# Second attention: the values of a pair as one block behind the second score unit, and one VectorE transpose for both heads of a unit

### What does this kernel compute?

```python
scores = jnp.einsum('bhqd,bhkd->bhqk', Q, K) / math.sqrt(HEAD_DIM)
scores = scores + mask[None, None]
m = jnp.max(scores, axis=-1, keepdims=True)
z = jnp.exp(scores - m)
S = z / (jnp.sum(z, axis=-1, keepdims=True) + ghost.reshape(1, -1, 1, 1))
A = jnp.einsum('bhqk,bhkd->bhqd', S, V)
A = A.transpose(0, 2, 1, 3).reshape(b, s, NHEAD * HEAD_DIM)
return A @ Wo_w.T + Wo_b
```

### Which lines change?

On TensorE, the products of pair n - 3 with the values were issued in two halves, key tiles 0 and 1 behind the second score unit of pair n, tiles 2 and 3 behind the third. Now all four stand behind the second. On VectorE, the two heads of a unit were transposed by two instructions; now one instruction covers both, and raises the same semaphore by two when it ends.

```diff
@@ step_b(n) of TensorE @@
                 if n >= 3:
-                    times_values_b(n - 3, (0, 1))
+                    all_values(n - 3)
 
                 scores(n, 2)
-                if n >= 3:
-                    times_values_b(n - 3, (2, 3))
                 if p in VALUE_STEPS:
@@ turn_squares(n, i) of VectorE @@
                 dve.wait_ge(c.s_exp, UNITS_OF_PAIR * n + 2 * i + 2)
                 if i == 0:
                     wait(dve, blocks_in(n), BLOCKS_IN * (n // 2))
-                for a in range(2):
-                    to = squares(n).rearrange("p g (a s q) -> p a s g q", a=2, s=SLOTS)[:, a, bass.ds(i, i + 1, step=3), :, :]
-                    dve.transpose(to, p_rows(i)[:, a, :].rearrange("p (k g q) -> p k g q", g=QUADS, q=SQ))\
-                       .then_inc(c.squares_ok, 1)
+                to = squares(n).rearrange("p g (a s q) -> p a s g q", a=2, s=SLOTS)[:, :, bass.ds(i, i + 1, step=3), :, :]
+                dve.transpose(to, p_rows(i).rearrange("p a (k g q) -> p a k g q", g=QUADS, q=SQ))\
+                   .then_inc(c.squares_ok, 2)
```

### What did one profiled run look like?

The page is one execution under the profiler, slowest core; times in us unless marked ns, Lnnn a source line. Parts: engine busy times, 40 slices in busy tenths (PEclk is TensorE's granted clock), DMA queues, the critical chain, the costliest instruction groups (busy, mean ns, idle before and its releaser), DMA issues. The chain is left out here.

```text
span 615.7 us, 11503 instructions
## 1 busy us (share of the span) xinstructions
PE 554.0 (90%) x3528; PEld 308.3 (50%) x3528; DVE 518.3 (84%) x1375; ACT 403.4 (66%) x1000; POOL 313.0 (51%) x342
## 2 busy tenths in 40 slices
PE   3799999999999899778999999999999999998763
PEld 2343343443444434455556666575655666655542
DVE  4768888989888885599999999999999899999423
ACT  2138888878888776555677676776676766757411
POOL 5654868446344442210765356655366743538440
PEclk9659999999999999897999999999999999999987
DMA  7100000000000000046666667576676676766810
GB/s 249 68 2 0 2 1 1 2 0 1 2 1 2 2 1 1 2 105 165 175 168 168 182 161 202 132 195 160 181 181 163 163 178 177 189 165 173 201 43 17
DMA packets 32782, 61.21 MB, mean 99 GB/s; under 512 B 9425, under 2 KB 15825, under 8 KB 32593
## 3 DMA queue, kind: packets, MB, share of 16 engines
q1 hardware_dynamic: 25808, 46.34, 30.0%
q10 hardware_dynamic: 6912, 14.14, 7.5%
HBM read 4.87 MB, written 1.05 MB: 10 GB/s over the span
## 5 line engine op out<-in xcount | busy, mean ns | idle before, releaser
L1043 DVE TENSOR_REDUCE neg_max<-ps 128x1 f32<-128x512 f32 x256 | 162.7, 685 | 24.6 <-PE ps L698 21.6
L1303 ACT ACTIVATE probs<-ps 128x512 f32<-128x512 f32 x256 | 141.4, 614 | 35.8 <-PE ps L705 35.6
L1367 ACT ACTIVATE probs<-ps,neg_max_b 128x128 f32<-128x128 f32 (+3 forms) x256 | 133.1, 532 | 28.7 <-DVE neg_max_b L1124 27.7
L1135 DVE STREAM_TRANSPOSE probs<-probs 128x128 f32<-128x128 f32 (+3 forms) x256 | 115.0, 487 | 6.7 <-ACT probs L1367 6.2
L1124 DVE CUSTOM_DVE_ANT_0 ps<-ps,causal_mask 128x128 f32<-128x128 f32 (+3 forms) x256 | 117.7, 501 | 3.4 <-PE ps L820 3.2
L820 PE MATMUL ps<-stack 64*128 64x128 f32 (+3 forms) x768 | 94.2, 351 | 6.8 <-ACT probs L1367 6.2
L698 PE MATMUL ps<-stack,q_stack 32*128 32x512 f32 x256 | 77.9, 524 | 9.4 <-DVE neg_max L1043 7.7
L820 PEld LDWEIGHTS ps<-stack 64*128 64x128 f32 x768 | 57.9, 187 | 55.1 <-ACT probs L1367 39.6
L705 PE MATMUL ps<-q_stack,stack 32*128 32x512 f32 x256 | 76.2, 501 | 1.2 <-DVE xn_lo L1079 1.2
L728 PE MATMUL ps<-probs,v_a 128*32 128x512 f32 x512 | 69.8, 617 | 4.4 <-ACT probs L1303 3.2
L698 PEld LDWEIGHTS ps<-stack,q_stack 32*128 32x128 f32 x256 | 29.5, 192 | 83.1 <-DVE neg_max L1043 62.6
(11 more groups left out here) (148 smaller groups left out, 964.2 us busy)
## 6 DMA issues: line engine op xcount, KB each, us to landing
probs<-probs SPq DMA_DIRECT2D x260, 104.0 KB, 2.6
q_stack<-probs SPq DMA_DIRECT2D x120, 104.0 KB, 2.6
probs<-probs ACTq DMA_DIRECT2D x92, 104.0 KB, 2.8
q_stack<-probs ACTq DMA_DIRECT2D x40, 104.0 KB, 2.8
v_b<-in_wb SPq DMA_DIRECT2D x1, 1536.0 KB, 7.9
x_res<-in_x SPq DMA_DIRECT2D x4, 256.0 KB, 4.2
out<-x_res SPq DMA_DIRECT2D x4, 256.0 KB, 2.4
bvb<-in_bvb SPq DMA_DIRECT2D x1, 512.0 KB, 6.6
```

Source lines behind the costliest of these rows:

```text
L1043: dve.tensor_reduce(c.neg_max[:, s % 2, j + a, qt:qt + 1], ps[:, n_bank(("N", s, i, a)), :], AX_X, ALU.max, negate=True).then_inc(c.n_free, 1)
L1135: dve.transpose(to, p_rows(i)[:, a, :].rearrange("p (k g q) -> p k g q", g=QUADS, q=SQ))\
L1303: act.activation(probs(j + a, kt), ps[:, t_bank(("T", n, a)), :], ACT.Exp, scale=SCALE_A)\
L1367: act.activation(p_rows(i)[:, a, :], ps[:, 2 * (i % 2) + a, 0:w], ACT.Exp, scale=-1.0, bias=c.neg_max_b[:, h, i:i + 1], accum_out=c.sum_b[ ...
```

### How fast was the old version?

| | |
|---|---|
| median of 3 runs | 619.58 us (617.13 to 626.25) |
| profiled execution: its time, its span | 617.54 us, 615.7 us |
| TensorE matmul (PE) busy | 554.0 us, 90% |
| VectorE (DVE) busy | 518.3 us, 84% |
| ScalarE (ACT) busy | 403.4 us, 66% |
| GpSimd (POOL) busy | 313.0 us, 51% |
| transposes of the squares, L1135 | 256 instructions, 115.0 us busy, 487 ns mean |
| values of the second attention, L854 (128x512 group, four forms) | 352 instructions, 58.0 us busy |

### What happened to the run time?

The kernel now needs 1.0% less time.

| | before | changed |
|---|---|---|
| median of 20 runs each | 620.21 us (617.13 to 627.88) | 612.56 us (610.77 to 620.95) |
| ratio to the kernel before | 1 | 0.990, 95% interval 0.9881 to 0.9919 |
| span of the profiled execution | 615.7 us | 611.1 us |
| VectorE busy | 518.3 us | 510.8 us |
| first to last start of the transposes | 260.9 to 576.4 us | 262.1 to 571.2 us |

The kernel became 1.0% faster. Some executions are slower whatever the kernel, and the ratio leaves them out, so it can differ from the quotient of two medians. The two medians differ by 7.65 us. In the two profiled executions the loop of the second attention, from its first transpose to its last, went from 315.5 to 309.1 us, so the gain lies there.

What follows compares the result with a forecast made beforehand. The prediction took VectorE to bound the second attention. Shorter transposes save 9.6 us, of which 9 count after waits, and the values' move stays hidden: 619.58 - 9 = 610.5 us, range 603.5 to 617.5.

Steps and rivals of the forecast that it cites:

- VectorE sets the pace of the second attention: Second attention, 32 pairs of heads: VectorE bounds it, busy 96.7 of 100 us between 380 and 480 us.
- The merged transpose saves 0.07 to 0.08 us a unit, 9.6 us in all: VectorE's transposes: one instruction over both heads costs what one of equal column count did; 0.30 us per pair, 32 pairs.
- Some of the saving goes back to waits: Second attention: TensorE is nearly full, so some pairs lose part to waits between engines; 9 of 9.6 us counted.
- The later third score unit stays hidden: TensorE's third score unit starts about 0.27 us later, ends near 410.4; VectorE comes to its maxima only at 411.08.
- ScalarE's wait for the finished values: Second attention: moving the values spares ScalarE part of this wait; no size given.
- The strongest way to the other side: Transpose saves nothing through longer strided output; third score unit, 0.27 us late in 29 pairs, holds up VectorE: 627.4 us.

### Why the prediction held, and which term was too large

The kernel became 1.0% faster, 620.21 to 612.56 us, because one VectorE instruction now transposes both heads of a unit. With that half of the change alone the ratio was 0.9906 (0.9872 to 0.994), like the 0.990 of the whole; with the values' new place alone it was 0.9986 (0.9958 to 1.0014). The forecast of 610.5 us, range 603.5 to 617.5, held. It held with a saving set too large, and with a wrong account of why the later score unit does no harm.

- **VectorE sets the pace of the second attention: right, but not for every microsecond.** It was busy 96.7 of 100 us there. Writes of zeros put behind the merged transposes test it. Three writes of one column added 6.7 us to VectorE's busy time in the loop, and the ratio went from 0.990 to 0.9968, which is 4.2 us; the loop of the profiled execution grew by 3.8. One write of 128 columns added 15.8 us, and the ratio went to 1.0085, which is 11.5 us more than the changed kernel; the loop grew by 10.9. So some 55 to 75% of what was added appeared, and the rest went into time in which VectorE had waited: with the larger dose the transposes waited for ScalarE 1.7 us instead of 7.1. The writes stand behind the transpose, so they do not test whether its earlier end, by 0.06 us, brings something of its own.
- **The merged transpose saves 0.07 to 0.08 us a unit, 9.6 us in all: the mechanism was right, the size too large.** The saving is 0.06 us a unit, 7.7 us in 128 units, by the distance between VectorE's instructions and by the transposes' busy time (115.0 to 107.3 us) alike. The step that was mis-sized set the new instruction at the duration of an old one of the same column count, 421 and 688 ns. It takes 434 and 705 ns, and its column costs (1242 - 434) / 768 = 1.05 ns. The Trainium skill, on the page Vector Engine (DVE) Microarchitecture Reference, section 5.2 Measured stream behaviour on trn2, gives about 75 ns per instruction after overlap and 1.0417 ns per column for built-in operations with one or two sources. The trace agrees with the column and shows 60 ns for the instruction that was taken away; here the measured 60 ns decides.
- **Some of the saving goes back to waits: right, and more than forecast.** The forecast gave back 0.6 of 9.6 us. Of the 7.7 us saved, 6.2 (5.0 to 7.4) reached the time, and VectorE's four main waits in the loop grew by 1.9 us, from 12.7 to 14.6.
- **The later third score unit stays hidden: right, with a wrong number.** The forecast subtracted a wait of 0.60 us before the unit's weight loads from the 0.87 us of values set ahead of it, and came to 0.27 us later. The unit started 0.66 us later, 2.86 instead of 2.20 us after the second. The weight loads had waited while matmuls of the values still ran: the values' block of 1.72 us from 407.68 reached to 409.40, and the scores started at 409.33. The wait was not free time of TensorE, so nothing could be hidden in it. The unit came later by what the block of the values had grown, from 1.72 to 2.37 us: as part of one block the second half took 0.65 us and not 0.87. In the pair shown, VectorE came to the maxima 0.13 us after the scores' end, where before it had been 0.96 us. Thus the margin was nearly used up, and that no wait followed was in part luck: VectorE's wait for scores of all units was 1.9 us in the loop, from 1.7. ScalarE's wait for the finished values became shorter, as forecast, from 23.4 to 12.2 us between 290 and 580 us, but the new place of the values alone left the time where it was. The Trainium skill, on the page Perfetto Trace Analysis, section Tensor Engine Instruction (MATMUL, LD_WEIGHTS), says that weight loads can be pulled ahead of matmuls in flight. The trace of before agrees: a weight load for the next matmul ran from 405.87 us for 0.19 us, beside a matmul that ran from 405.86 us for 0.40 us.
- **The strongest way to the other side did not come about.** It wanted a merged transpose that saves nothing and a third unit that holds VectorE up each time, for 627.4 us. The merged transpose saved 0.06 us a unit. With the new place of the values alone, the kernel took 617.59 us against 619.91, no slower.

Whether the values' new place adds a little on top of the shorter transposes is open: 0.9906 without it and 0.990 with it lie within each other's intervals. In the profiled executions the loop was 2.0 us shorter with it alone (315.5 to 313.5) and 2.5 us shorter with it on top of the transposes (311.6 to 309.1), but these are single executions, and the times do not confirm it.

### What carries over to other kernels?

On an engine that is busy some 95% of a loop, merging two of its instructions is worth what the distance between instruction starts shows (here 0.06 us), and not the difference between old durations (0.07 to 0.08 us); and even there some of it (here 1.5 of 7.7 us) goes into waits. A wait in front of a weight load is not idle time of TensorE as long as matmuls before it run: 13.7 us of such waiting vanished with the values' new place alone, and the ratio stayed at 0.9986. Where a dose of work is to test which engine sets the pace, it has to be measured first, by the spacing it causes and by the engine's busy time in the loop; three writes of 59 ns each came to 0.06 us together.

### What did the runs show of the hardware?

A VectorE write of one column lasts 59 ns but lengthened the way from a transpose to the work behind the next two maxima by 0.04 us, and three in a row, whose durations overlap, by 0.06 us. A write of 128 columns lasts 165 ns and lengthened it by 0.15 us. A transpose over two heads with the longer strided output took 13 to 17 ns more than one of the same column count over a single head.
